# New instruction orders on all five engines of a convolution and WKV kernel

## What was changed

The five lists of steps are rewritten. The steps are the same, each on its engine as before, and no instruction changes; only their order on each engine does. [...] Parts of the diff:

```diff
 SP_ORDER = """
-    windows.1.2 to.0.0 windows.1.1 to.0.2 to.0.4 to.0.6 to.0.8 windows.1.0 to.0.10 pixels.2 windows.2.2 to.1.0-3
-    windows.2.1 to.1.4-6 windows.2.0 to.1.7-11 pixels.3 to.2.0 store.0.0 windows.3.2 to.2.1-3 store.0.1
-    windows.3.1 store.0.2 to.2.4 store.0.3 windows.3.0 to.2.5 store.0.4 to.2.6-8 store.0.5 to.2.9-11 store.0.6
-    store.1.0-2 to.3.0 store.1.3 to.3.1-4 store.1.4 to.3.5-10 store.1.5 to.3.11 store.1.6 store.2.0-6 store.3.0-6
+    windows.1.2 to.0.0 windows.1.1 to.0.2 to.0.4 to.0.6 to.0.8 to.0.10 pixels.2 windows.1.0 to.1.0-1 windows.2.2
+    to.1.2-3 windows.2.1 to.1.4-11 pixels.3 windows.2.0 store.0.0 to.2.0 windows.3.2 to.2.1-2 windows.3.1 to.2.3
+    store.0.1-2 to.2.4 store.0.3 windows.3.0 to.2.5 store.0.4 to.2.6-9 store.0.5 to.2.10-11 store.0.6 to.3.0-2
+    store.1.0 to.3.3 store.1.1-3 to.3.4-6 store.1.4 to.3.7-11 store.1.5-6 store.2.0-6 store.3.0-6
 """
 ACT_ORDER = """
-    high.0.2 scale1.1 high.0.3 scales.1 decays.0 to.0.1 windows.0.11 windows.1.0 high.0.4 windows.1.1 to.0.3
-    high.0.5 windows.1.2-3 to.0.5 windows.1.4 to.0.7 high.1.0 to.0.9 to.0.11 windows.1.5 high.1.1 windows.1.6
-    scale2.0 windows.1.7 high.1.2 biased.0.0 exp.0.0 windows.1.8 exp.0.1 biased.0.1 windows.1.9 exp.0.2
-    windows.1.10 biased.0.2 exp.0.3-4 biased.0.3 invert.0.0 exp.0.5 biased.0.4 invert.0.1 high.1.3 windows.1.11
...
-    gate.2.0-3 finish.1.5 gate.2.4-6 logs.2 square.2.0 invert.2.8 deviation.2.0 finish.1.6 invert.2.9 square.2.1
-    scale2.3 deviation.2.1 finish.2.0 invert.2.10 exp.3.0 invert.2.11 square.2.2 exp.3.1 deviation.2.2 exp.3.2
...
+    scale1.0 scales.0 spread.0.0-1 windows.0.0-1 spread.0.2 high.0.0 spread.0.3 windows.0.2-4 high.0.1
+    windows.0.5-6 decays.0 windows.0.7 high.0.2 to.0.1 high.0.3 windows.0.8-10 scale1.1 windows.0.11 scales.1
+    high.0.4 windows.1.0-1 to.0.3 windows.1.2-3 to.0.5 high.0.5 windows.1.4 to.0.7 high.1.0 windows.1.5 to.0.9
+    windows.1.6 to.0.11 windows.1.7 high.1.1 scale2.0 high.1.2 biased.0.0 exp.0.0 biased.0.1 exp.0.1 biased.0.2
+    exp.0.2 windows.1.8-10 biased.0.3 high.1.3 exp.0.3-4 windows.1.11 biased.0.4 high.1.4-5 biased.0.5 exp.0.5
...
+    gate.2.0-3 finish.1.5 gate.2.4-6 logs.2 scale2.3 square.2.0 invert.2.8 finish.1.6 deviation.2.0 invert.2.9
+    finish.2.0 exp.3.0 square.2.1 invert.2.10 exp.3.1 deviation.2.1 invert.2.11-12 square.2.2 exp.3.2
...
 """
 POOL_ORDER = """
-    shift.0 mask.0.0 low.0.0 mask.0.1-3 low.0.1 mask.0.4 low.0.2 shift.1 low.0.3 mask.0.5 low.0.4 mask.1.0 low.0.5
-    low.1.0 mask.1.1 low.1.1 mask.1.2 weigh.0.0 low.1.2 weigh.0.1 mask.1.3 weigh.0.2-3 mask.1.4 weigh.0.4
-    quotient.0.0 low.1.3 weigh.0.5 low.1.4 mask.1.5 weigh.0.6 low.1.5 quotient.0.1 shift.2 quotient.0.2-5 mask.2.0
...
+    shift.0 mask.0.0 low.0.0 mask.0.1 low.0.1 mask.0.2 low.0.2 mask.0.3-4 low.0.3 shift.1 mask.0.5 mask.1.0
+    low.0.4-5 mask.1.1-2 low.1.0-1 weigh.0.0-1 low.1.2 mask.1.3 weigh.0.2 mask.1.4 weigh.0.3 mask.1.5 low.1.3
+    weigh.0.4-5 quotient.0.0 weigh.0.6 low.1.4-5 quotient.0.1 shift.2 quotient.0.2-3 mask.2.0 quotient.0.4-5
...
 """
 PE_ORDER = """
-    mean1.0 negated.0 square1.0 scales.0 convolve.0.0-2 mean1.1 convolve.0.3-4 negated.1 convolve.0.5-7 square1.1
-    convolve.0.8 scales.1 convolve.0.9-15 transposes.0 parts.0.0-1 convolve.1.0 mean2.0 output.0 square2.0
-    convolve.1.1-2 bias.0 values.0.0 keys.0.0 convolve.1.3 values.0.1 keys.0.1 convolve.1.4 keys.0.2 values.0.2
-    convolve.1.5 keys.0.3 convolve.1.6 keys.0.4 values.0.3 convolve.1.7 values.0.4 keys.0.5 convolve.1.8
...
+    mean1.0 negated.0 square1.0 scales.0 transposes.0 convolve.0.0-3 mean1.1 convolve.0.4 negated.1 convolve.0.5-7
+    square1.1 convolve.0.8 scales.1 convolve.0.9-15 output.0 parts.0.0-1 convolve.1.0 mean2.0 convolve.1.1
+    square2.0 convolve.1.2-3 bias.0 values.0.0 keys.0.0 convolve.1.4 values.0.1 keys.0.1 convolve.1.5 values.0.2
+    keys.0.2 convolve.1.6 values.0.3 convolve.1.7 keys.0.3 convolve.1.8 keys.0.4 values.0.4 convolve.1.9
...
 """
 DVE_ORDER = """
-    stats1.0.0-2 negate1.0 means1.0 prepare.0.0-2 split.0.0-1 spread.0.0-3 stats1.1.0 high.0.4 spread.0.4 high.0.5
-    stats1.1.1 spread.0.5 stats1.1.2 spread.0.6 negate1.1 add.0.0 high.0.6-7 spread.0.7 means1.1 add.0.1
-    stats2.0.0 add.0.2 stats2.0.1 add.0.3 stats2.0.2-3 place.0.0 add.0.4 stats2.0.4 add.0.5 stats2.0.5 place.0.1
-    projections.0 aggregate.0 means2.0 norms2.0 output.0 weights2.0 bias.0 add.1.0 stats2.1.0 scan.0.0
-    stats1.2.0-1 scan.0.1 sums.0.0 stats1.2.2 scan.0.2 sums.0.1 scan.0.3 add.1.1 stats2.1.1 negate1.2 scan.0.4
...
-    scaled.2.4 scan.3.4 weigh.3.5 scan.3.5 sums.3.3 scaled.2.5 sums.3.4 weigh.3.6 scan.3.6 sums.3.5-6 scan.3.7
-    scaled.2.6 scan.3.8-10 sums.3.7-9 scan.3.11 join.3.7 sums.3.10 join.3.8 scan.3.12 sums.3.11 join.3.9-10
...
+    stats1.0.0-2 negate1.0 prepare.0.0 means1.0 prepare.0.1-2 split.0.0 spread.0.0-2 split.0.1 spread.0.3
+    stats1.1.0 spread.0.4 stats1.1.1 high.0.4-7 stats1.1.2 add.0.0 negate1.1 stats2.0.0 spread.0.5-6 means1.1
+    spread.0.7 add.0.1-2 projections.0 stats2.0.1 add.0.3 stats2.0.2-3 place.0.0 add.0.4 stats2.0.4 add.0.5
+    stats2.0.5 place.0.1 output.0 aggregate.0 means2.0 norms2.0 weights2.0 bias.0 add.1.0 stats2.1.0 scan.0.0
+    stats1.2.0 scan.0.1 stats1.2.1 scan.0.2 stats1.2.2 add.1.1 sums.0.0 scan.0.3 add.1.2 stats2.1.1 scan.0.4
...
+    sums.3.2 weigh.3.5 scan.3.4-5 weigh.3.6 sums.3.3 scaled.2.5 scan.3.6 sums.3.4-6 scan.3.7 scaled.2.6 scan.3.8-9
+    sums.3.7 scan.3.10 sums.3.8 scan.3.11-12 join.3.7 sums.3.9 join.3.8 sums.3.10-11 scan.3.13 join.3.9 scaled.3.0
...
```

More of the change, by code:

```diff
@@ L233 @@
[L233 to L242, removed]
@@ new lines @@
+    windows.0.5-6 decays.0 windows.0.7 high.0.2 to.0.1 high.0.3 windows.0.8-10 scale1.1 windows.0.11 scales.1
+    high.0.4 windows.1.0-1 to.0.3 windows.1.2-3 to.0.5 high.0.5 windows.1.4 to.0.7 high.1.0 windows.1.5 to.0.9
+    windows.1.6 to.0.11 windows.1.7 high.1.1 scale2.0 high.1.2 biased.0.0 exp.0.0 biased.0.1 exp.0.1 biased.0.2
+    exp.0.2 windows.1.8-10 biased.0.3 high.1.3 exp.0.3-4 windows.1.11 biased.0.4 high.1.4-5 biased.0.5 exp.0.5
+    invert.0.0 exp.0.6 biased.0.6 invert.0.1 gates.0 gate.0.0-6 logs.0 scale1.2 invert.0.2-3 scales.2 windows.2.0
@@ new lines @@
+    invert.0.4 windows.2.1 invert.0.5 high.2.0 windows.2.2 invert.0.6 scale2.1 windows.2.3 invert.0.7
+    windows.2.4-5 exp.1.0 windows.2.6 invert.0.8 windows.2.7 high.2.1 square.0.0 exp.1.1 windows.2.8-9
+    invert.0.9-10 exp.1.2 deviation.0.0 high.2.2 windows.2.10 high.2.3 square.0.1 exp.1.3 deviation.0.1 high.2.4
+    invert.0.11-12 exp.1.4 finish.0.0 windows.2.11 square.0.2 invert.0.13 finish.0.1 exp.1.5 deviation.0.2
+    invert.1.0 high.2.5 scale1.3 square.0.3 invert.1.1 scales.3 finish.0.2 windows.3.0-1 deviation.0.3
@@ new lines @@
+    windows.3.2-3 exp.1.6 windows.3.4 square.0.4 invert.1.2 windows.3.5 invert.1.3 deviation.0.4 windows.3.6
+    high.3.0 invert.1.4 finish.0.3 square.0.5 windows.3.7 invert.1.5 deviation.0.5 windows.3.8 finish.0.4 high.3.1
+    windows.3.9 invert.1.6 square.0.6 invert.1.7-8 deviation.0.6 gates.1 gate.1.0-3 finish.0.5 gate.1.4
+    windows.3.10 gate.1.5-6 logs.1 scale2.2 windows.3.11 invert.1.9 high.3.2 square.1.0 deviation.1.0 invert.1.10
+    exp.2.0 square.1.1 finish.0.6 exp.2.1 high.3.3 invert.1.11 deviation.1.1 invert.1.12 exp.2.2 invert.1.13
@@ new lines @@
+    square.1.2 exp.2.3 deviation.1.2 finish.1.0 exp.2.4 square.1.3 finish.1.1 invert.2.0 deviation.1.3 exp.2.5
+    high.3.4 invert.2.1 square.1.4 exp.2.6 invert.2.2 high.3.5 deviation.1.4 finish.1.2 square.1.5 invert.2.3-4
+    deviation.1.5 invert.2.5 finish.1.3 square.1.6 invert.2.6 deviation.1.6 invert.2.7 finish.1.4 gates.2
+    gate.2.0-3 finish.1.5 gate.2.4-6 logs.2 scale2.3 square.2.0 invert.2.8 finish.1.6 deviation.2.0 invert.2.9
+    finish.2.0 exp.3.0 square.2.1 invert.2.10 exp.3.1 deviation.2.1 invert.2.11-12 square.2.2 exp.3.2
@@ new lines @@
+    deviation.2.2 finish.2.1 exp.3.3 invert.2.13 square.2.3 exp.3.4 deviation.2.3 finish.2.2 square.2.4
+    deviation.2.4 exp.3.5 invert.3.0 exp.3.6 invert.3.1 square.2.5 finish.2.3 invert.3.2 deviation.2.5 invert.3.3
+    square.2.6 invert.3.4 deviation.2.6 invert.3.5 finish.2.4 invert.3.6 gates.3 gate.3.0-6 logs.3 invert.3.7-8
+    finish.2.5 square.3.0 invert.3.9-10 finish.2.6 square.3.1 deviation.3.0-1 invert.3.11 finish.3.0 square.3.2-3
+    invert.3.12 deviation.3.2 finish.3.1 deviation.3.3 square.3.4 invert.3.13 finish.3.2 deviation.3.4 square.3.5
@@ L253 @@
+    finish.3.3 square.3.6 deviation.3.5 finish.3.4 deviation.3.6 finish.3.5-6
 """
 POOL_ORDER = """
-    shift.0 mask.0.0 low.0.0 mask.0.1-3 low.0.1 mask.0.4 low.0.2 shift.1 low.0.3 mask.0.5 low.0.4 mask.1.0 low.0.5
-    low.1.0 mask.1.1 low.1.1 mask.1.2 weigh.0.0 low.1.2 weigh.0.1 mask.1.3 weigh.0.2-3 mask.1.4 weigh.0.4
-    quotient.0.0 low.1.3 weigh.0.5 low.1.4 mask.1.5 weigh.0.6 low.1.5 quotient.0.1 shift.2 quotient.0.2-5 mask.2.0
```

(81 more changed lines are left out.)

21 lines of the change are left out of this document (9 added, 12 removed).

## The computation

```python
x = x + _L0_conv_ref(_gn(x), w3, w5, w7)     # group norm, depthwise 3x3/5x5/7x7 convolution of 32 channels each, residual
x = x + _L1_conv_ref(_gn(x), Wk, Wv, Wr, Wo, ln_g, ln_b, w_decay, u)

# _L1_conv_ref, with xs = the pixels as a sequence of T = 56*56 tokens
k, v, r = (einsum('btc,dc->btd', xs, W) for W in (Wk, Wv, Wr))
x_fwd = wkv_scan(-exp(w_decay), u, k, v)
x_bwd = flip(wkv_scan(-exp(w_decay), u, flip(k, 1), flip(v, 1)), 1)
h = sigmoid(r) * 0.5 * (x_fwd + x_bwd)
h = (h - mean(h)) * rsqrt(var(h) + 1e-5) * ln_g + ln_b     # over the channels
out = einsum('btc,dc->btd', h, Wo)

# wkv_scan, without its rescaling by the running maximum:
# p = decay*p + exp(k)*v, q = decay*q + exp(k), y = (p_before + exp(u+k)*v) / (q_before + exp(u+k))
```

## Where the time went without the edit

| | before |
|---|---|
| median of 3 runs | 342.52 us (340.78 to 343.11) |
| profiled execution, its own time | 341.83 us |
| its span (core 6, the slowest) | 340.0 us |
| spans of the 8 cores | 332.4 to 340.0 us |
| VectorE busy | 287.6 us, 85% |
| TensorE busy | 283.1 us, 83% |
| ScalarE busy | 216.6 us, 64% |
| GpSimd busy | 173.3 us, 51% |
| mean granted TensorE clock, core 6 | 0.909 |

### Its profile

How to read it: one execution, slowest core, us unless ns; L and a number is a source line. 1 busy time by engine, 2 the same in 40 slices (tenths; PEclk the granted TensorE clock), 3 DMA queues, 4 the chain that set the end, 5 groups by cost and what they waited for, 6 DMA issues and landing times. The chain is left out here.

```text
span 340.0 us, 5044 instructions; the slowest of 8 cores (332.4 to 340.0 us)
## 1 busy us (share of the span) xinstructions
PE 283.1 (83%) x1546; PEld 164.3 (48%) x1546; DVE 287.6 (85%) x442; ACT 216.6 (64%) x404; POOL 173.3 (51%) x193
## 2 busy tenths in 40 slices
...
GB/s 184 320 109 74 96 104 132 141 3 105 98 31 142 3 8 135 65 21 102 45 68 24 0 22 53 0 81 84 48 21 2 41 20 20 13 8 20 40 64 48
...
## 3 DMA queue, kind: packets, MB, share of 16 engines
...
...
## 5 line engine op out<-in xcount | busy, mean ns | idle before, releaser
L1301 DVE TENSOR_TENSOR_SCAN states<-decay_ps,states,terms 96x448 f32<-96x448 f32 x96 | 104.1, 1125 | 0.6
L975 PE MATMUL conv_ps<-planes,wmat_hi 128*128 128x196 f16 x576 | 82.0, 256 | 8.4 <-ACT wmat_hi L673 6.9
L975 PE MATMUL conv_ps<-planes,wmat_lo 128*128 128x196 f16 x288 | 73.6, 255 | 0.0
L975 PEld LDWEIGHTS conv_ps<-planes,wmat_hi 128*128 128x128 f16 x576 | 54.4, 101 | 26.5 <-issue 17.8
L1311 DVE SCALAR_TENSOR_TENSOR states<-terms,eu,states 96x896 f32<-96x896 f32 x56 | 64.8, 1179 | 0.9
L859 POOL TENSOR_TENSOR states<-states 96x448 f32<-96x448 f32 x28 | 34.9, 1248 | 57.1 <-ACT states L747 57.1
L857 POOL TENSOR_TENSOR yfirst<-states 96x448 f32<-96x448 f32 x28 | 33.9, 1220 | 29.4 <-DVE states L1311 13.2
L981 PE MATMUL v_ps<-ring,wg 96*96 96x448 f32 x80 | 43.8, 631 | 4.2 <-DMA ring<-xpix 4.1
L981 PE MATMUL k_ps<-ring,wg 96*96 96x448 f32 x88 | 44.3, 586 | 2.8 <-DVE wg L1258 1.3
L745 ACT ACTIVATE states<-states 96x448 f32<-96x448 f32 x56 | 31.7, 566 | 17.6 <-DVE states L1311 17.6
L1016 PE MATMUL ln_ps<-th,cst 96*96 96x448 f32 x48 | 26.1, 628 | 11.0 <-DVE th L1322 6.4
...
## 6 DMA issues: line engine op xcount, KB each, us to landing
...
```

What stands on the lines that cost most here:

```text
L975: last = pe.matmul(conv_ps[t % 2][:, side * PLANE:(side + 1) * PLANE], tap, view[:, bh:bh + BI, bw:bw + BJ], start=(at == 0), stop=(at == ...
L1301: dve.tensor_tensor_scan(state[:, buf(n, g), skip:size], aw.broadcast_to([C, size - skip]), pixels(term, n, g, 1, skip), first, ALU.mult, ...
```

## A guess before measuring

VectorE was taken as the bound, so only its idle stretches and instructions stretched by GpSimd could give time: 342.5 - 1.5 - 2 - 0.5 = 338.5, plus 0.7 for new short waits, 339.2 us, range 334.5 to 344.5.

## On the chip

New time over old: 0.971, so faster.

| | before | after |
|---|---|---|
| median time | 342.81 us (4 runs, 340.78 to 343.12) | 332.5 us (332.48 and 332.58) |
| profiled execution, its own time | 341.83 us | 332.48 us |
| its span, slowest core | 340.0 us (core 6) | 330.7 us (core 2) |
| spans of the 8 cores | 332.4 to 340.0 us | 323.6 to 330.7 us |
| VectorE busy | 287.6 us, 85% | 286.7 us, 87% |

The ratio of the mean times is 0.971 (95% interval 0.965 to 0.978): 9.9 us faster by the means (10.3 us between the medians). Two of the four executions of the new kernel, at 339 and 341 us, ran at a slower clock on cores 4 to 7 (0.86 to 0.89) and are left out.

The account below looks back on a forecast made before the run.

Parts of the forecast that it names:

- VectorE bounds the kernel: From the first scans of image 0 to some 10 us before the end VectorE sets the pace, 48.78 us busy of 50.
- the sum: Whole kernel: 342.5 - 1.5 - 2 - 0.5 = 338.5 us, plus 0.7 for new short waits, 339.2 us.
- The start: Image 0: first scan 2 to 3 us earlier by the ring transfers, transposes delay 1 to 1.5; net 1.5 us gained.
- 2 us for the scale of image 3: Around 249 us: VectorE's 2.91 us wait for the norm's scale shrinks as ScalarE takes that step six steps earlier; 2 us.
- 0.5 us for the gate products: Gate product at 321.95 us took 1.38 us beside a GpSimd step, neighbours 0.62; separating such pairs gains 0.5 us.
- The tail keeps its chain: End of the kernel: its chain stays as it was, no gain counted.
- New short waits give back 0.7 us: Elsewhere in the kernel: new short waits give something back, 0.7 us added to the time.
- If the vectors land late and each image loses 1 us, 346 us: First convolution slides 3 us, scans starve 1 us in each of four images: 346 us; slower by over 1% had 0.16.

## Looking back

### Why the prediction missed, point by point

The kernel got 9.9 us faster by the means (medians 342.8 and 332.5 us); 339.2 us with a range from 334.5 was forecast. **The main cause of the outcome: VectorE, which sets the pace, does the same 241.5 us of work between its first scan and its last product, but loses 19.8 us there instead of 27.2 (mean of 8 cores), and starts 1.6 us sooner.** The 7.4 us are 3.3 us of short gaps, mostly behind its own results, 2.3 us of waits for other engines, above all TensorE and ScalarE, and 1.8 us of stretching by GpSimd. No part of the new lists that was tried alone brought more than 4.4 us; what the parts bring together is measured only for the five lists as a whole.

- "VectorE bounds the kernel, so time can only come from its idle stretches and from instructions that GpSimd stretches": right as to the engine. The stretch from 50 to 75 us holds 19.6 us of its work instead of 15.1, that from 225 to 275 us 47.5 instead of 43.3.
- **The step that failed is the sum: it counted idle time at two places and one stretched product, 4 us in all, took the rest of VectorE's path as full, and set the changes elsewhere down as a loss of 0.7 us.** The row that read 48.78 us busy of 50 made it look full, but 27.2 us of losses were spread over the whole path, 7.3 of them in gaps of 0.1 to 0.2 us that no list of waits shows. The new list puts a scan directly before the sum that reads it once instead of 7 times, and a weighing before its scan twice instead of 9 times; each such pair costs 0.17 to 0.2 us. That is about 2.4 of the 3.3 us (13 pairs), and the gain stays at 2.3 us when GpSimd's steps are cut to 8 of 448 columns. It wasn't to be had singly: with 15 such places mended in the old VectorE list alone, the short gaps fell by 1.8 us and the kernel took 356.6 us, 4% longer, for waits of 10.4 and stretches of 4.7 us more.
- The start, "1.5 us gained: the ring transfers earlier, less the transposes": near in size on the mean core (1.6 us), too small for the slowest, and the mechanism was right but for two of its readings. The transposes waited 7.4 to 8.4 us for the vectors and cost 0.8 us of lead, not 1 to 1.5. The lists give TensorE one convolution part more ahead of the first values (four parts of image 1 instead of three), not two. The last ring transfer was issued later (at 45.6 to 47.5 us instead of 43.6 to 45.1) and was 6.6 to 8.0 us under way instead of 7.6 to 10.9, with no windows ahead of it; so it landed at 52.8 to 54.7 us instead of 51.8 to 55.8: sooner only on the cores that had been late. The wait for them differed by core before (0.8 to 4.1 us); cores that waited 2.8 us or more also ran 3.4 to 6.8 us at half clock (0.50 granted) from 53.0 to 56.1 us on, in or right behind that wait, and began their scans at 59 to 62 us, the others at 56 to 57. After the change no core's clock fell there. The gain is 1.6 us in the mean and 3.4 us on core 6 (61.3 to 57.9). With the new lists up to here and the old ones behind, the kernel took 345.3 us, 1% longer, as the scans met two waits of 2.9 and 2.3 us at the seam between the lists.
- "2 us for the scale of image 3": right that it goes, and near in size. In the mean VectorE had waited 1.4 us for it, 2.9 on core 6; now none. With only the lists from that norm on taken new, the kernel took 337.7 us (4.4 us less), so this part alone brings somewhat under half. Moving ScalarE's step by itself wasn't tried.
- "0.5 us for the gate products": too small, and one-sided. All seven lost their stretch, 1.5 us, squares, norms and weights 3.0 more and the bounds 0.4; but sums are stretched 2.6 us more and placements 0.5. The list doesn't keep GpSimd out of VectorE's way so much as trade one overlap for another: net 1.8 us.
- The idea of the schedule, that the long steps of GpSimd and VectorE come one after the other, isn't what made most of the gain. With GpSimd's multiplications cut to 8 of 448 columns, so that stretches are 1 to 2 us, the old order took 333.4 us and the new one 325.0: 8.4 us stay between the medians, 6.0 of 9.0 in the mean of the cores.
- "The tail keeps its chain": nearly. The last 10 us of VectorE's work up to its last product took 17.0 us instead of 17.7 in the mean of the cores.
- "New short waits give back 0.7 us": they give back more, about 2.1 us of lead right after the first scans and 2 in the second half of image 2, but the order between brings more than that, as above.
- "If the vectors land late and each image loses 1 us, 346 us": neither happened. The transposes waited, but the convolution slid by 0.8 us and not by 3, and only image 2 lost over 1 us (66.6 instead of 65.1 us from its first scan to that of image 3), which others made up.

Left open: how much of the 2.3 us of waits is TensorE's clock. Before, every core ran 10 to 20 us at half clock between 234 and 261 us (14.5 in the mean); after, four cores 6.8 us and four none (3.4 in the mean), and in one profile of the new kernel the time from the eighth scan of image 2 to the first of image 3 is 32.1 to 32.2 us on cores that kept the clock and 34.6 to 34.7 on those that didn't. That speaks for up to 2.5 us on a core. With GpSimd's multiplications cut to 8 columns both orders ran 3.8 us (in the mean) at half clock there, and the gain in waits was gone (8.5 us in the old order, 8.9 in the new), while 6.0 us of the mean gain stayed. So this fall of the clock isn't the main cause either, but it or GpSimd may own the waits' share; these runs don't part the two. And spare matmuls that kept the clock up in the old order, at 0.83 instead of 0.51 in the late 20 us, gave 340.3 us, 0.4% less with an interval that holds zero, though they cost TensorE's time themselves. What of the lead in images 1 and 2 belongs to which swap wasn't tried.
